# First attention of a two-layer decoder block: scores in four 64x64 quadrants, V and value products with crossed batches, dummy products ahead of and in the loop

## The edit

Keys are read straight from the turned context instead of k_pad, and each 64-row product of scores goes to one quadrant of the array: rows by head half r, columns by r^c, with c the sequence of the tile. The padded copy, its clearing and its four loads go. The values are loaded into a tile V of their own, with the two sequences' halves crossed on partitions, without the wait for the context's last use. The value products are eight of 34 columns with 64 stationary columns in place of four of 68 with 128. Scores run one tile ahead in place of two, with two banks each. Ahead of scores, from tile 1 on, two dummy bf16 products of 256 columns go into the unused bank halves; sixteen of 512 columns go ahead of the loop. ScalarE takes the result of a tile in one square and one copy.

```diff
             for k in range(QUARTERS):
-                sp.dma_start(m.C[:, quarter(k), :], m.ctx_v[:, quarter(k), :]).then_inc(sm.c_in[k], 16)
+                sp.dma_start(m.V[:, quarter(k), 0:S], m.ctx_v[:, quarter(k), 0:S]).then_inc(sm.c_in[k], 16)
+                for at in range(2):
+                    rows, half = slice(S * (1 - at), S * (2 - at)), slice(S * at, S * (at + 1))
+                    sp.dma_start(m.V[half, quarter(k), S:P], m.ctx_v[rows, quarter(k), S:P]).then_inc(sm.c_in[k], 16)
...
-                dve.tensor_tensor(m.c_t[z][:, :], banks[n % SCORE_BANKS], m.decay[n % len(m.decay)][:, :], ALU.mult).then_inc(sm.weighed, 1)
+                product = m.banks[:, 1024 * z:1024 * (z + 1)].rearrange("p (c x) -> p c x", c=2)[:, :, 0:256]
+                dve.tensor_tensor(m.c_t[z][:, :].rearrange("p (c x) -> p c x", c=2), product,
+                                  m.decay[n % len(m.decay)][:, :].rearrange("p (c x) -> p c x", c=2), ALU.mult).then_inc(sm.weighed, 1)
...
-                for r in range(2):
-                    ins = pe.transpose(banks[bank][:, P * r:P * (r + 1)], m.g_nat[:, order, r, :], m.ident[:, :])
+                for c in range(2):
+                    for r in range(2):
+                        at = P * (r ^ c) + S * c
+                        ins = pe.matmul(banks[bank][:, at:at + S], m.g_nat[:, order, r, :], m.ident[:, S * c:S * (c + 1)], start=True, stop=True)
...
+            def fill(n):
+                for c in range(2):
+                    pe.matmul(banks[2 * (n % 2) + c][:, 256:512], m.decay_l[0:K, 0, :], m.decay_l[0:K, 0:2, :], start=True, stop=True)
             def scores(n):
-                reach(pe, sm.weighed, n - SCORE_BANKS + 1)
+                reach(pe, sm.weighed, n - 1)
+                if n > 0:
+                    fill(n)
                 for c in range(2):
-                    ins = pe.matmul(banks[n % SCORE_BANKS].rearrange("p (k c s) -> p k c s", k=MASKS, c=2)[:, :, c, :],
-                                    m.k_pad[:, 2 * n + c].rearrange("p r t -> p (r t)"),
-                                    m.q_masked[:, :, P * n + S * c:P * n + S * (c + 1)], start=True, stop=True)
+                    keys = slice(P * n + S * c, P * n + S * (c + 1))
+                    for r in range(2):
+                        rows, at = slice(S * r, S * (r + 1)), r ^ c
+                        ins = pe.matmul(banks[2 * (n % 2) + c][S * at:S * (at + 1), 0:256].rearrange("p (k s) -> p k s", k=MASKS),
+                                        context[rows, keys], m.q_masked[rows, :, keys], start=True, stop=True)
                 ins.then_inc(sm.scored, 1)
...
                 for k in range(MASKS):
-                    ins = pe.matmul(banks[6 + n % 2][:, 4 * W * k:4 * W * (k + 1)], m.c_t[n % 2][:, P * k:P * (k + 1)], tile[:, k], start=True, stop=True)
+                    for c in range(2):
+                        ins = pe.matmul(banks[6 + n % 2][S * c:S * (c + 1), 2 * W * k:2 * W * (k + 1)], m.c_t[n % 2][:, 256 * c + S * k:256 * c + S * (k + 1)],
+                                        tile[:, k, c], start=True, stop=True)
...
-            for n in range(AHEAD):
-                scores(n)
+            scores(0)
+            pe.wait_ge(sm.operands, 1 + QUARTERS)
+            for _ in range(EARLY):
+                pe.matmul(banks[3], m.decay_l[0:S, 0, :], m.decay_r[0:S, 0, 0:4, :], start=True, stop=True)
             pe.wait_ge(sm.row_max, 1)
             pe.wait_ge(sm.rows_in, 32)
             for n in range(AHEAD):
                 decay(n)
             for n in range(TILES):
+                if n + 1 < TILES:
+                    scores(n + 1)
                 if n + AHEAD < TILES:
-                    scores(n + AHEAD)
                     decay(n + AHEAD)
                 values(n)
...
-                for c in range(2):
-                    half = slice(S * c, S * (c + 1))
-                    sums = banks[6 + n % 2][half, 0:2 * NH0 * W].rearrange("p (k c r w) -> p c r k w", c=2, r=2, w=W)[:, c]
-                    act.activation(m.hsq[k % 2][half, i].rearrange("p (r k) d -> p r k d", r=2), sums[:, :, :, 0:DH0], ACT.Square)
-                    ins = act.copy(m.num[k % 2][half, i].rearrange("p (r k) w -> p r k w", r=2), sums)
-                ins.then_inc(sm.sums_out, 1)
+                sums = banks[6 + n % 2][:, 0:NH0 * W].rearrange("p (k r w) -> p r k w", r=2, w=W)
+                act.activation(m.hsq[k % 2][:, i].rearrange("p (r k) d -> p r k d", r=2), sums[:, :, :, 0:DH0], ACT.Square)
+                act.copy(m.num[k % 2][:, i].rearrange("p (r k) w -> p r k w", r=2), sums).then_inc(sm.sums_out, 1)
```

More of the change, by code:

```diff
@@ L131, in l0_attention @@
     QUARTERS, QT = 4, TILES // 4
-    MASKS, SCORE_BANKS, AHEAD = 4, 4, 2
+    MASKS, AHEAD, EARLY = 4, 2, 16
     ACT_MASKS = 3
@@ L189, in _ @@
             step = Chain(pool, m.const_step)
-            for r in range(2):
-                step.link(pool.memset(m.k_pad[S * r:S * (r + 1), :, 1 - r, :], 0.0))
-            pool.sem_inc(sm.padded, 1)
             step.link(pool.memset(m.ident[:, :], 0.0))
@@ L247, in values @@
                 reach(pool, sm.av_done, QT * (k - 1))
-                heads = [S, QT * NH0, DH0]
+                heads = [S, QT, MASKS, DH0]
                 rows, slot = slice(QT * NH0 * k, QT * NH0 * (k + 1)), slice(QT * NH0 * (k % 2), QT * NH0 * (k % 2 + 1))
[L250 to L256, removed]
+                for at, c in ((0, 0), (1, 0), (0, 1), (1, 1)):
+                    half, r = slice(S * at, S * (at + 1)), at ^ c
+                    out = m.values[half, slot, r, 0:DH0].rearrange("p (i c k) d -> p i c k d", c=2, k=MASKS)[:, :, c]
+                    raw = m.V[half, quarter(k), :].rearrange("p i (c k d) -> p i c k d", c=2, d=DH0)[:, :, c]
+                    mean = m.value_mean[half, rows].rearrange("p (i c k) -> p i c k", c=2, k=MASKS)[:, :, c]
+                    pool.tensor_tensor(out, raw, mean.unsqueeze(3).to_broadcast(heads), ALU.subtract).then_inc(sm.values, 1)
+                pool.wait_ge(sm.values, 4 * (k + 1))
+            pool.wait_ge(sm.values_clear, 4)
             values(0)
@@ L318, in value_mean @@
             def value_mean(k):
-                dve.wait_ge(sm.c_in[k], 16)
+                dve.wait_ge(sm.c_in[k], 48)
                 mean = m.value_mean[:, QT * NH0 * k:QT * NH0 * (k + 1)]
-                step.link(dve.tensor_reduce(mean, m.C[:, quarter(k), :].rearrange("p i (h d) -> p (i h) d", d=DH0), AX, ALU.add))
+                step.link(dve.tensor_reduce(mean, m.V[:, quarter(k), :].rearrange("p i (h d) -> p (i h) d", d=DH0), AX, ALU.add))
                 dve.tensor_scalar(mean, mean, 1.0 / DH0, None, ALU.mult).then_inc(sm.value_mean, 1)
             step.link(dve.memset(m.values[:, :, :, :], 0.0))
-            for c in range(2):
-                dve.memset(m.values[S * c:S * (c + 1), :, c, DH0:W], 1.0).then_inc(sm.values_clear, 1)
+            for at, c in ((0, 0), (1, 0), (0, 1), (1, 1)):
+                ones = m.values[S * at:S * (at + 1), :, at ^ c, DH0:W].rearrange("p (i c k) w -> p i c k w", c=2, k=MASKS)[:, :, c]
+                dve.memset(ones, 1.0).then_inc(sm.values_clear, 1)
             dve.wait_ge(m.gates_loaded, 16)
@@ L561, in context_gates @@
                     pe.wait_ge(sm.ct_in[n // QT], 16)
-                    ins = pe.matmul(gate_columns(n), context[:, P * n:P * (n + 1)], m.gate_w[:, 1, :], start=n == 0, stop=False)
-                ins.then_inc(sm.context_done, 1)
+                    pe.matmul(gate_columns(n), context[:, P * n:P * (n + 1)], m.gate_w[:, 1, :], start=n == 0, stop=False)
             pe.wait_ge(sm.gate_w, 1)
@@ L580, in _ @@
                 pe.wait_ge(ready, 1)
-                for r in range(2):
-                    ins = pe.transpose(banks[bank][:, P * r:P * (r + 1)], m.g_nat[:, order, r, :], m.ident[:, :])
+                for c in range(2):
+                    for r in range(2):
+                        at = P * (r ^ c) + S * c
+                        ins = pe.matmul(banks[bank][:, at:at + S], m.g_nat[:, order, r, :], m.ident[:, S * c:S * (c + 1)], start=True, stop=True)
                 ins.then_inc(done, 1)
             pe.wait_ge(sm.gmax, 1)
-            pe.transpose(banks[6][:, 0:P], m.gmax_t[:, 0, :], m.ident[:, :])
-            pe.transpose(banks[6][:, P:2 * P], m.gmax_t[:, 1, :], m.ident[:, :]).then_inc(sm.gmax_turned, 1)
+            for c in range(2):
+                for r in range(2):
+                    ins = pe.matmul(banks[6][S * c:S * (c + 1), P * r:P * (r + 1)], m.gmax_t[:, r ^ c, S * c:S * (c + 1)], m.ident[:, :], start=True, stop=True)
+            ins.then_inc(sm.gmax_turned, 1)
+            def fill(n):
+                for c in range(2):
+                    pe.matmul(banks[2 * (n % 2) + c][:, 256:512], m.decay_l[0:K, 0, :], m.decay_l[0:K, 0:2, :], start=True, stop=True)
             def scores(n):
-                reach(pe, sm.weighed, n - SCORE_BANKS + 1)
+                reach(pe, sm.weighed, n - 1)
```

(26 more changed lines are left out.)

## The program it belongs to

```python
# x: (64, 64, 128), ctx: (64, 64, 128); 8 heads of 16
def _L0_xattn_ref(q, k, v, ...):            # q = layernorm(x), k = v = ctx
    gi = concat([q, k, v]); ig = gi @ igate_w.T + igate_b; fg = gi @ fgate_w.T + fgate_b
    cs = cumsum(log_sigmoid(fg))
    log_D = where(tril, cs[:, None] - cs[None, :], -inf) + ig
    max_log_D = max(log_D, -1)
    C = (qh @ kh.T / sqrt(16)) * exp(log_D - max_log_D)
    normalizer = maximum(abs(C.sum(-1)), exp(-max_log_D))
    h = (C / (normalizer + 1e-6)) @ vh
    return (h - mean(h)) / sqrt(var(h) + 1e-5) * out_w
x = x + tanh(g_xattn[0]) * _L0_xattn_ref(_layernorm(x), ctx, ctx, ...)
x = x + tanh(g_ffn[0]) * quantized_ffn(_layernorm(x), ...)
x = x + tanh(g_xattn[1]) * second_attention(_layernorm(x), ctx, mask, ...)   # 16 heads of 8
x = x + tanh(g_ffn[1]) * mixture_of_8_experts(_layernorm(x), ...)            # top 2
```

## The kernel as it stood

| | us |
|---|---|
| time, median of 3 runs | 345.14 (344.46 to 350.05) |
| the profiled execution: its time, span of its slowest core | 345.68, 344.0 |
| busy over the span: TensorE, VectorE, ScalarE, GpSimd | 248.6, 236.7, 177.8, 112.0 |
| the loop of the first attention, first to last value product | 66.1 to 135.4 |
| TensorE's wait for the row transfers ahead of it | 5.1 |
| in the stretch 60 to 140: VectorE's c_t product waits for TensorE | 7.6 |
| the same stretch: TensorE's value products wait for c_t | 5.4 |
| VectorE's c_t product, mean of 32 | 0.690 |
| ScalarE's square and copy of half a tile, means | 0.271, 0.254 |
| granted clock as a share of full speed, slice 223.6 to 232.2 | 0.5 |

### One profiled run, no edit

One profiled execution on the slowest core, in us unless ns is written; L12 is line 12 of the kernel. 1 busy time (PEld: TensorE's weight loads), 2 busy tenths in 40 slices (PEclk: granted clock), 3 DMA queues, 4 the chain that ended last, 5 costly groups with the idle time before them and its releaser, 6 DMA issues. The chain is left out here.

```text
span 344.0 us, 4769 instructions; the slowest of 8 cores (334.5 to 344.0 us)
## 1 busy us (share of the span) xinstructions
PE 248.6 (72%) x1530; PEld 191.7 (56%) x1530; DVE 236.7 (69%) x551; ACT 177.8 (52%) x393; POOL 112.0 (33%) x152
## 2 busy tenths in 40 slices
PE   0789966699799887004756437498879766999996
PEld 0789853488587776003222115182359735788875
DVE  4899779876978787884669978940660054587773
ACT  1168850277579779523948545442160103876660
POOL 8781040303357443515725200479000000002221
PEclk9999999999999898555888657856985556799999
DMA  5999922100000000000259955086701310140001
GB/s 140 266 174 156 251 67 62 33 3 0 2 0 3 0 1 0 0 0 3 16 126 287 168 73 61 13 187 146 159 0 16 39 10 0 61 190 0 2 0 31
DMA packets 53908, 23.61 MB, mean 69 GB/s; under 512 B 41300, under 2 KB 49340, under 8 KB 53580
## 3 DMA queue, kind: packets, MB, share of 16 engines
q1 hardware_dynamic: 53596, 23.32, 31.9%
q10 hardware_dynamic: 288, 0.00, 0.0%
HBM read 20.09 MB, written 3.23 MB: 68 GB/s over the span
## 5 line engine op out<-in xcount | busy, mean ns | idle before, releaser
L607 PEld LDWEIGHTS banks<-values,c_t 128*128 128x128 f32 x256 | 34.5, 198 | 12.1 <-DVE c_t L417 8.1
L607 PE MATMUL banks<-values,c_t 128*128 128x68 f32 x256 | 34.1, 277 | 5.5 <-DVE c_t L417 5.4
L591 PE MATMUL banks<-q_masked,k_pad 128*128 128x256 f32 x128 | 37.5, 421 | 0.0
L1550 POOL TENSOR_TENSOR KT<-KT,stage_xt 128x512 f32<-128x512 f32 x6 | 7.8, 1296 | 89.8 <-DVE stage_xt L1579 89.8
L417 DVE TENSOR_TENSOR c_t<-banks,decay 128x512 f32<-128x512 f32 x32 | 21.9, 690 | 11.2 <-PE banks L607 7.6
L1628 ACT ACTIVATE W_raw<-banks,b_cols 128x512 f32<-128x512 f32 x32 | 21.1, 685 | 11.1 <-PE banks L1650 9.5
L591 PEld LDWEIGHTS banks<-q_masked,k_pad 128*128 128x128 f32 x128 | 24.2, 209 | 2.7 <-issue 0.3
L684 ACT ACTIVATE decay<-banks 128x512 f32<-128x512 f32 x32 | 19.0, 597 | 12.3 <-PE banks L598 12.0
L252 POOL TENSOR_TENSOR values<-C,value_mean 64x1024 f32<-64x1024 f32 x8 | 15.5, 1936 | 28.3 <-DVE value_mean L322 27.7
L694 ACT ACTIVATE hsq<-banks 64x128 f32<-64x128 f32 x64 | 17.4, 271 | 11.4 <-PE banks L607 10.9
L562 PE MATMUL banks<-gate_w,C 128*128 128x16 f32 x64 | 14.5, 372 | 11.1 <-DMA C<-in_ctx_t_dram 11.1
(11 more groups left out here) (336 smaller groups left out, 670.4 us busy)
## 6 DMA issues: line engine op xcount, KB each, us to landing
X<-in_x_dram SPq DMA_DIRECT2D x4, 512.0 KB, 9.2
C<-in_ctx_t_dram SPq DMA_DIRECT2D x4, 512.0 KB, 9.9
k_pad<-in_ctx_t_dram SPq DMA_DIRECT2D x4, 512.0 KB, 10.6
C<-in_ctx_v_dram SPq DMA_DIRECT2D x4, 512.0 KB, 6.9
W_raw<-in_W_dram SPq DMA_DIRECT2D x1, 2048.0 KB, 13.2
rel_dram<-C SPq DMA_DIRECT2D x8, 256.0 KB, 3.7
W_raw<-rel_dram SPq DMA_DIRECT2D x8, 256.0 KB, 6.2
C<-weight_dram SPq DMA_DIRECT2D x2, 1024.0 KB, 6.0
```

The source lines that it names most:

```text
L591: ins = pe.matmul(banks[n % SCORE_BANKS].rearrange("p (k c s) -> p k c s", k=MASKS, c=2)[:, :, c, :], m.k_pad[:, 2 * n + c].rearrange("p r ...
L607: ins = pe.matmul(banks[6 + n % 2][:, 4 * W * k:4 * W * (k + 1)], m.c_t[n % 2][:, P * k:P * (k + 1)], tile[:, k], start=True, stop=True)
```

## Forecast, written ahead of the run

TensorE was to bound the loop's first quarter, VectorE almost as much later. Savings of 3 us (first quarter), 4 (other quarters) and 1.5 (early dummies), less 0.5 (doubled small transposes), made 8 us: 337 us, range 331 to 344.

## Timing with the edit

The kernel now needs 7.5% more time.

The changed kernel takes 373.15 us (371.57 to 373.64, 4 runs) against 347.6 us before (344.46 to 350.81, with a fourth run added): ratio 1.0753, 95% interval 1.0672 to 1.0834. Every ratio here compares fast executions alone, as some executions of a kernel run a few per cent longer with the cores of one die at a lower granted clock, so it can differ a little from the quotient of two medians. The profiled execution has a span of 371.2 us on its slowest core (core 5), and seven of the eight cores take 363.9 to 371.2 us. Core 7 takes 350.2 us, with the same program. In the three other executions all eight cores take 363.7 to 371.7 us.

The account below looks back on a forecast made before the run.

Parts of the forecast that it names:

- What bounds the loop: Loop of the first attention: TensorE sets the pace in the first quarter, VectorE limits almost as much later (14.00 of 16 us busy).
- Scores at 0.5 us: Scores of a tile in the first attention's loop: about 0.5 us on four quadrants, against about 0.9 us before.
- values at 0.5 to 0.9: Value products of a tile in the first attention's loop: 0.5 to 0.9 us, against about 0.85 us before.
- dummies 0.2: Two dummy products in a tile of the first attention's loop: about 0.2 us added.
- 1.4 to 1.8 us a tile: TensorE's time for a tile of the first attention's loop after the change, against 1.98 us before.
- the way to the other side: First attention's loop: shape changes drain the array and the clock is lost, 2.2 us a tile, 352 us; slowdown over 2%: 0.07.
- The sixteen dummies ahead of the loop save 1.5 us: Ahead of the first attention's loop: they fill the wait for row transfers that slows the clock, saving about 1.5 us.

## Review

### Why the prediction was wrong

The main cause of the 25 us: TensorE ran the whole loop of the first attention at 1.2 GHz on seven of eight cores, the lower of its clock's two levels (512 columns of bf16 took 0.43 us, against 0.22 in the fast tiles of the kernel before). A tile took 3.15 us where it took 1.98 before, and the loop 95.7 us where it took 69.3, while core 7, at 2.4 GHz for about its first ten tiles, took 1.83 us for the same instructions. When six f32 products on all 128 rows ahead of the loop and two more dummies a tile kept the clock up, with all else of the change in place, the kernel took 338.87 us.

- **What bounds the loop (TensorE early, VectorE nearly as much later): right for the kernel before, and after the change at the high clock alone.** With the clock held by more dummies, a tile is 2.05 us and TensorE waits 0.97, 0.69 and 1.01 us for VectorE's product in the second and third quarter. At the low clock TensorE sets the pace throughout, and VectorE's product waits 40.1 us for the scores.
- **Scores at 0.5 us, values at 0.5 to 0.9, dummies 0.2, so 1.4 to 1.8 us a tile: about right, at the high clock alone.** Core 7 shows scores 0.59, values 0.59, dummies 0.33 and decay 0.32, together 1.83 us, just above the range, with the dummies as the term that was too small. The quadrants do run side by side: eight instructions of 256 columns in 0.59 us, where four whole-array ones need 0.87. The decay product holds the engine for 0.32 us where it was 0.22 before: about 0.1 us, which goes with the change of shape behind it. The Trainium skill, TensorEngine Tiling (Array Packing), "Key Properties", says that changing the tiling mode drains the engine; these rows agree, and the price is small.
- **The step that failed: the prices at the high clock were taken to hold on every core.** The prediction put all its terms at the high clock and named the loss of the clock only as the way to the other side, at 2.2 us a tile and 352 us, with a chance of 0.07 for any slowdown over 2%. It is what happened, and its size was off too: 3.15 us a tile. Two rows should have raised the chance. The first tile of the kernel before ran slowly beside a granted clock of 1.00 (its value products took 1.31 us against 1.00 later), so the loop starts low and must raise the clock by its own work. And the products it raised it with, 128x128 with 256 columns, are those that the change took out. The kernel before fell to the low clock behind a wait of 1.90 us on its slowest core, but was back within two tiles.
- **The sixteen dummies ahead of the loop save 1.5 us by filling the wait, so that the first tiles aren't slow: wrong.** They are bf16 on 64 rows and ran at 0.43 us each throughout. Only core 7 was at the high clock in the tiles behind them. With four f32 products on all 128 rows in their place all eight cores were high at the start of the loop; whether the rows or the type did it, no run tells.
- **The parts.** Scores alone put back on the whole array: 349.67 us, all cores high. Value products alone put back: 388.26 us, four cores low throughout and four from the first long wait on. So it is the quadrant scores, and not the narrow values, that leave the clock low. With the quadrants kept, neither guard was enough alone: the f32 start on 128 rows gave 357.24 to 367.94 us, four dummies a tile 383.98, and only both together 338.87. Why some cores rise with them and others not, in one execution, the runs leave open.
- **The two dummies a tile** did not keep the clock up. Without any dummies the kernel took 353.44 us, 20 us less than with them; about 17 us of that is the two dummies' own time at the low clock (0.54 us a tile).
- **A full queue did not bring the high clock.** TensorE was busy 16.00 of 16 us at 1.2 GHz, and the loop stayed there to its end. The Trainium skill, TensorE: Matmul & The Clock Gate ("What's actually happening"), says that the throttled state is the default and activity releases it. The start at the low clock agrees; what the seven cores did all through the loop did not release it.

### What to carry to other kernels

Before moving products from the whole array to quadrants, ask what keeps the clock up: a loop that is full by busy time can stay at half speed for its whole length, and one wait of 1.2 to 2 us can put it there. Read the clock from the spacing of products of known size (0.43 us for 512 bf16 columns is the low level, 0.22 the high), on every core, and not from the granted clock before its first recorded fall. If quadrants are wanted, bring the clock up right ahead of the loop (here f32 products on all 128 rows did it), leave little idle time behind them (0 to 1.1 us where it held on every core), and check on every core that the loop holds it through its waits; price everything that is added as a guard at the low clock too.

### What the runs showed that I had not expected

- In one execution the same program ran 333.1 us on one core and 379.2 us on another (four dummies a tile). Of these 46 us 43 lie in the loop (65.4 against 108.5 us from the first to the last value product), at 2.05 against 3.58 us a tile.
- With two dummies a tile a loop at the high clock fell behind VectorE's first long wait on core 7 (1.62 us) and stayed low; with four a tile, waits of 0.97 and 0.69 us passed and all cores held the clock where it was high at the start. Without that start 14 of 40 cores took less than 340 us with four dummies, and one of 32 less than 363 with two. With four dummies the waits are shorter as well (0.97 in place of 1.62 us), and no run tells whether the shorter wait or the added products held the clock.
- Without dummies five of eight cores of the profiled execution rose at some time in the loop, to 1.5 us a tile; with two a tile only one did.
